# Moving index and rounding steps of an expert router from GpSimd to ScalarE

### Which function is being tuned?

```python
sx, ix = jax.lax.top_k(sim[0], TOPK)
sy, iy = jax.lax.top_k(sim[1], TOPK)
all_scores = (sx[..., :, None] + sy[..., None, :]).reshape(b, n, H, TOPK * TOPK)
all_indices = (ix[..., :, None] * NUM_KEYS + iy[..., None, :]).reshape(b, n, H, TOPK * TOPK)
scores, pk = jax.lax.top_k(all_scores, TOPK)
indices = jnp.take_along_axis(all_indices, pk, axis=-1)
wd = down_embed[indices]
wu = up_embed[indices]
h = jnp.einsum('bnd,bnhkd->bnhk', x, wd)
h = gelu_new(h)
h = jax.nn.softmax(scores, axis=-1) * h
out = jnp.einsum('bnhk,bnhkd->bnd', h, wu)
```

### What was edited?

GpSimd's `decode` keeps only the pair sums; the scaling of one index and the conversion of both go to ScalarE (`indices_out`). GpSimd's `routed` keeps only two subtractions; the f16 weight, the division by 32, its rounding (by adding and taking off a large constant) and the high part go to ScalarE (`expert_parts`), with constants in a small tile `shift`. Two one-element products (`held_p`) are left out. On GpSimd `routed` moves from after subtraction 1 to after subtraction 4, and `decode` from after 3 to after 5. VectorE's index search of the next tile now waits for ScalarE's conversion (`s_ij`) instead of GpSimd's `s_dec`.

```diff
@@ decode (GpSimd)
-                pool.wait_ge(s_simu, m + 1)
-                nc.gpsimd.tensor_tensor(held_p[:], held_q[:], held_q[:], ALU.mult)
-                nc.gpsimd.tensor_scalar(ix[:], i8[:, 0:FH, :], float(KEYS), None, ALU.mult)
-                nc.gpsimd.tensor_copy(iy[:], i8[:, FH:QG, :])
-                pool.drain()
+                pool.wait_ge(s_ij, m + 1)
                 pairs(nc.gpsimd, code, ix[:], iy[:])
                 pool.drain().then_inc(s_dec, 1)
@@ routed (GpSimd)
-                pool.wait_ge(s_ec, m + 1)
-                pool.wait_ge(s_pf, m + 1)
-                reach(pool, s_rtp, m)
-                nc.gpsimd.tensor_tensor(held_p[:], held_q[:], held_q[:], ALU.mult)
-                nc.gpsimd.tensor_copy(rt[:, 2], pf[:].rearrange("p h k -> p (h k)"))
-                nc.gpsimd.tensor_scalar(eh[:], ecode[:], 1.0 / ELO, None, ALU.mult)
-                pool.drain()
+                pool.wait_ge(s_part, m + 1)
                 nc.gpsimd.tensor_tensor(rt[:, 3], pf[:].rearrange("p h k -> p (h k)"), rt[:, 2], ALU.subtract)
-                nc.gpsimd.tensor_scalar(eh[:], eh[:], -(ELO - 1) / (2.0 * ELO), ROUNDER, ALU.add, ALU.add)
-                pool.drain()
-                nc.gpsimd.tensor_scalar(eh[:], eh[:], -ROUNDER, None, ALU.add)
-                pool.drain()
-                nc.gpsimd.tensor_copy(rt[:, 0], eh[:])
-                nc.gpsimd.tensor_scalar(el[:], eh[:], float(ELO), None, ALU.mult)
-                pool.drain()
                 nc.gpsimd.tensor_tensor(rt[:, 1], ecode[:], el[:], ALU.subtract).then_inc(s_rt, 1)
@@ the period (GpSimd)
                 low(m, i, 1, left)
                 if left > 3:
                     sums(m + 3)
-                if left > 2:
-                    routed(m + 2)
-                low(m, i, 2, left)
-                low(m, i, 3, left)
-                if left > 3:
-                    decode(m + 3)
-                for j in range(4, AG):
+                for j in range(2, AG):
                     low(m, i, j, left)
+                    if j == 4 and left > 2:
+                        routed(m + 2)
+                    if j == 5 and left > 3:
+                        decode(m + 3)
@@ ScalarE
+            def indices_out(m):
+                act.wait_ge(s_simu, m + 1)
+                reach(act, s_dec, m)
+                nc.scalar.activation(ix[:], i8[:, 0:FH, :], ACT.Copy, scale=float(KEYS))
+                nc.scalar.activation(iy[:], i8[:, FH:QG, :], ACT.Copy).then_inc(s_ij, 1)
+
+            def expert_parts(m):
+                act.wait_ge(s_ec, m + 1)
+                reach(act, s_rt, m)
+                reach(act, s_rtp, m)
+                nc.scalar.activation(e1[:], ecode[:], ACT.Identity, bias=shift[:, 0:1], scale=1.0 / ELO).then_inc(s_e1, 1)
+                act.wait_ge(s_pf, m + 1)
+                nc.scalar.activation(rt[:, 2], pf[:].rearrange("p h k -> p (h k)"), ACT.Copy)
+                act.wait_ge(s_e1, m + 1)
+                nc.scalar.activation(e2[:], e1[:], ACT.Identity, bias=shift[:, 1:2]).then_inc(s_e2, 1)
+                act.wait_ge(s_e2, m + 1)
+                nc.scalar.activation(rt[:, 0], e2[:], ACT.Identity, bias=shift[:, 2:3])
+                nc.scalar.activation(el[:], e2[:], ACT.Identity, bias=shift[:, 3:4], scale=float(ELO)).then_inc(s_part, 1)
@@ the period (ScalarE)
                     high(m, i, j)
+                    if left > 2 and j == 3:
+                        expert_parts(m + 2)
+                    if left > 3 and j == 4:
+                        indices_out(m + 3)
                     if left > 3 and j == 5:
                         softmax_exp(m + 3)
@@ index search (VectorE)
-                    reach(dve, s_dec, m)
+                    reach(dve, s_ij, m)
```

More of the change, by code:

```diff
@@ L1313, in experts @@
         held_i = sb("held_i", [P, 1])
-        held_p = sb("held_p", [P, 1])
-        held_q = sb("held_q", [P, 1])
         s8 = sb("s8", [P, QG, TOPK])
@@ L1330, in experts @@
         ecode = sb("ecode", [P, FH * TOPK])
-        eh = sb("eh", [P, FH * TOPK])
+        e1 = sb("ea1", [P, FH * TOPK])
+        e2 = sb("ea2", [P, FH * TOPK])
+        shift = sb("shift", [P, 4])
         el = sb("el", [P, FH * TOPK])
@@ L1363, in experts @@
         s_dec = sem("e_dec")
+        s_ij = sem("e_ij")
+        s_e1 = sem("e_e1")
+        s_e2 = sem("e_e2")
+        s_part = sem("e_part")
+        s_shift = sem("e_shift")
         s_ohc = sem("e_ohc")
@@ L1504, in low @@
                 nc.gpsimd.tensor_tensor(gp[i][:, 1, :, ts], gh[i][:, j], gp[i][:, 0, :, ts], ALU.subtract).then_inc(s_gl, 1)
-            nc.gpsimd.memset(held_q[:], 1.0)
-            pool.drain()
+            for k, value in enumerate((-(ELO - 1) / (2.0 * ELO), ROUNDER, -ROUNDER, -ROUNDER * ELO)):
+                nc.gpsimd.memset(shift[:, k:k + 1], value)
+            pool.drain().then_inc(s_shift, 1)
             for m in range(2):
@@ L1586, in _ @@
                 similar(1, 1, side)
+            act.wait_ge(s_shift, 1)
             softmax_exp(0)
+            indices_out(0)
+            expert_parts(0)
             pad(0)
@@ L1592, in _ @@
             softmax_exp(1)
+            indices_out(1)
             turned(0, 0)
@@ L1597, in _ @@
                 similar(3, 1, side)
+            expert_parts(1)
             pad(1)
             softmax_exp(2)
+            indices_out(2)
             def period(m, it, i, first, left):
```

### What does the profiler show before the change?

How to read it: one execution, slowest core, us unless ns; L and a number is a source line. 1 busy time by engine, 2 the same in 40 slices (tenths; PEclk the granted TensorE clock), 3 DMA queues, 4 the chain that set the end, 5 groups by cost and what they waited for, 6 DMA issues and landing times.

```text
span 3222.8 us, 105016 instructions
## 1 busy us (share of the span) xinstructions
PE 2912.0 (90%) x39299; PEld 2091.5 (65%) x39299; DVE 2871.4 (89%) x8365; ACT 1608.2 (50%) x2421; POOL 2254.3 (70%) x2961
## 2 busy tenths in 40 slices
PE   5888888888888756599999999999999999999999
PEld 2333444344343335378888888888888888888888
DVE  4889898889898846599999999999999999999996
ACT  3333333333433222366666656666666666666664
POOL 4889999989998810366666666666666666676664
PEclk8899999899999876699999999999999999999999
DMA  4233323333222221000000000000000000000000
GB/s 148 83 102 105 94 89 94 98 94 104 94 88 89 79 61 52 17 19 19 21 22 23 17 21 22 22 18 21 22 22 17 21 22 22 17 21 22 22 15 15
DMA packets 118569, 157.74 MB, mean 49 GB/s; under 512 B 15168, under 2 KB 82656, under 8 KB 117568
## 3 DMA queue, kind: packets, MB, share of 16 engines
q1 hardware_dynamic: 118208, 152.10, 15.5%
HBM read 105.92 MB, written 33.55 MB: 43 GB/s over the span
## 4 chain that ended last, share of the span: by engine, by line
DVE 43%; DVEq 8%; issue 6%; PE 2%; POOL 0%; POOLq 0%
DVE uh L1795 8%; DVE stage L1808 8%; DVE i L1737 6%; DVEq L1799 4%; DVE vl L1798 4%; DVE s L1728 4%; DVE vl L1800 3%; DVE ecode L1776 3%; DVE pos L1751 2%; DVE vl L1801 1%; DVEq L1746 1%; DVE top L1745 1%; DVE ey L1815 1%; DVEq L1765 1%; PE ps_o L1686 0%
## 5 line engine op out<-in xcount | busy, mean ns | idle before, releaser
L1504 POOL TENSOR_TENSOR gp<-stage,gp 128x512 f16<-128x512 f32 x512 | 592.2, 1162 | 543.8 <-DVE uh L1795 295.1
L1661 PE MATMUL ps_h<-ext,down_t 128*128 128x128 f16 x4096 | 716.6, 220 | 0.6 <-ACT stage L1570 0.6
L1662 PE MATMUL ps_h<-ext,down_t 128*128 128x128 f16 x4096 | 715.2, 220 | 0.0
L1663 PE MATMUL ps_h<-ext,down_t 128*128 128x128 f16 x4096 | 715.1, 220 | 0.0
L404 POOL TENSOR_TENSOR prod<-state,q_s 128x512 f32<-128x512 f32 x512 | 643.5, 1269 | 91.9 <-DVE state L708 91.4
L873 PE MATMUL o_ps<-prod,red 128*128 128x512 f32 x1024 | 567.5, 639 | 107.3 <-DVE og L638 105.4
L1686 PE MATMUL ps_o<-up_s,gp 128*128 128x256 f16 x2048 | 559.0, 273 | 26.4 <-POOL gp L1504 23.9
L1579 ACT ACTIVATE gp<-stage 128x512 f16<-128x512 f32 x512 | 321.2, 627 | 519.3 <-DVE stage L1808 519.1
L1688 PE MATMUL ps_o<-up_s,gp 128*128 128x256 f16 x2048 | 558.4, 273 | 0.0
L1687 PE MATMUL ps_o<-up_s,gp 128*128 128x256 f16 x2048 | 558.4, 273 | 0.0
L708 DVE TENSOR_TENSOR_SCAN state<-fb,carry,kv 128x512 f32<-128x512 f32 x320 | 401.1, 1267 | 48.4 <-POOL prod L404 38.0
(11 more groups left out here) (228 smaller groups left out, 5657.2 us busy)
## 6 DMA issues: line engine op xcount, KB each, us to landing
v_d<-v_dram SPq DMA_DIRECT2D x192, 256.0 KB
v_s<-v_p SPq DMA_DIRECT2D x192, 64.0 KB, 2.0
x_in<-in_L_attn_x SPq DMA_DIRECT2D x16, 512.0 KB, 4.0
v_dram<-v_f SPq DMA_DIRECT2D x16, 512.0 KB, 3.1
x_res<-in_L_attn_x SPq DMA_DIRECT2D x16, 512.0 KB, 6.0
x2t_dram<-x2t SPq DMA_DIRECT2D x16, 512.0 KB, 3.5
x_dram<-x SPq DMA_DIRECT2D x16, 512.0 KB, 4.4
exs<-x2t_dram SPq DMA_DIRECT2D x64, 128.0 KB, 2.2
```

The costliest lines, as they stand in the source:

```text
L1504: nc.gpsimd.tensor_tensor(gp[i][:, 1, :, ts], gh[i][:, j], gp[i][:, 0, :, ts], ALU.subtract).then_inc(s_gl, 1)
L1661: nc.tensor.matmul(out_k, down_t[:, 0, c, l, :], xt[i][:, 0, c, :], start=c == 0, stop=False)
L1662: nc.tensor.matmul(out_k, down_t[:, 0, c, l, :], xt[i][:, 1, c, :], start=False, stop=False)
L1663: last = nc.tensor.matmul(out_k, down_t[:, 1, c, l, :], xt[i][:, 0, c, :], start=False, stop=c == EG - 1)
```

### How long did it take before?

| | before |
|---|---|
| median of three runs | 3224.24 us (3223.76 to 3224.33) |
| profiled execution | 3224.59 us, span 3222.8 us |
| TensorE (PE) busy | 2912.0 us, 90% |
| VectorE (DVE) busy | 2871.4 us, 89% |
| ScalarE (ACT) busy | 1608.2 us, 50% |
| GpSimd (POOL) busy | 2254.3 us, 70% |
| chain that ended last | DVE 43%, DVEq 8%, issue 6%, PE 2% |

### Faster or slower?

Faster: a run takes 1.1% less time than it did.

| | before | after |
|---|---|---|
| median | 3224.28 us | 3188.54 us (3185.91 to 3191.06, 4 runs) |
| ratio, 95% interval | | 0.9887 [0.9875, 0.9900] |
| span of the profiled execution | 3222.8 us | 3186.1 us |
| start of one tile's output operation to the next, mean of 57 in the loop | 29.22 us | 28.73 us |

The change makes the kernel 35.7 us faster. The direction was forecast; the size was forecast at 25 us, and the range ended at 3189 us, 0.5 us above the measurement.

What follows compares the result with a forecast made beforehand. The prediction took VectorE to bound the expert loop by a little, with TensorE bounding after the change. TensorE's wait gives 26 us, less 1 us for longer chains in the first two tiles: 3199 us, between 3189 and 3214 us.

Steps and rivals of the forecast that it cites:

- VectorE bounds by a little and TensorE is just behind: Expert loop before the change: VectorE busy 1167 us of 1200 us and setting the pace by a little, TensorE busy 1185 us.
- VectorE gets 1.9 us a tile back and comes to 27.3 us: Expert loop: without collisions with GpSimd subtractions, VectorE loses 0.98 + 0.89 = 1.9 us a tile, to some 27.3 us.
- TensorE gives back only its wait: Expert loop: TensorE then bounds; 0.36 us on some 61 full tiles is 22 us, at 0.5 us 31 us; taken 26 us.
- ScalarE gets seven activations: Expert loop: seven small activations at 0.35 us, about 2.5 us a tile with some 10 us free, should delay no matrix product.
- the last term of the sum: First two tiles of the expert loop: longer chains between engines cost 1 us, given back from the gain.
- TensorE's floor: Expert loop: once VectorE is relieved, TensorE bounds, so only its wait, 0.36 us a tile, comes back.
- the entry term: First two tiles of the expert loop: 1 us of the gain given back for longer chains between engines.
- The rival that GpSimd's last subtraction and its hand-over to TensorE set the old pace: Expert loop, from an experiment's forecast: leaving out 3.55 us of TensorE's products a tile gives about 3030 us; no chance stated.

### Why was the prediction right in its direction and short in its size?

The main cause. Before, VectorE set the loop's pace, 29.2 us a tile: with 3.55 us of TensorE's products left out of every tile of the old kernel, the period stayed at 29.21 us. Part of VectorE's time was collisions with GpSimd: the profile showed a one-hot of 2.20 us that takes 1.22 us alone, and a product of 1.32 us that takes 0.43 us alone, each started under a GpSimd subtraction that came late because routing and decode stood ahead of it. With the change both are at 1.23 and 0.43 us. TensorE, which needs about 28.7 us a tile, then set the pace, and the period fell by only 0.49 us, to 28.73 us. That is 27.8 of the 35.7 us; 5 us more came at the loop's entry, before the first output.

Point by point:

- VectorE bounds by a little and TensorE is just behind: right. The chain that ended last went from 43% VectorE to 55% TensorE, and TensorE's idle time in 1200 us from 14.6 us to 1.2 us.
- VectorE gets 1.9 us a tile back and comes to 27.3 us: nearly. With 3.55 us of TensorE's work left out in both kernels, so that VectorE sets the pace in both, the periods are 29.21 and 27.57 us, a difference of 1.64 us. VectorE's busy time in the full kernels fell by 1.95 us a tile; in the changed kernel without these products the low one-hots (`low_hot`) run into GpSimd more than in the full changed kernel (654 ns on the mean against 572 ns, four a tile, 0.33 us). The forecast also left a collision out of its sum: the subtraction `ex` on VectorE, 0.50 us before and 0.23 us after.
- TensorE gives back only its wait, 0.36 us a tile by its modelled ends and perhaps 0.5 us, 26 us in all: the mechanism was right, and the size nearly: 0.49 us over 57 intervals is 27.8 us. The higher of the two figures was nearer, and starts would have shown it: in 41 tiles before, the step from the last hidden product to the first combining product behind that wait was 0.57 us on the mean, and it is 0.06 us after. 1.6 us of the 27.8 us come from the first interval alone; the 56 after it fell by 0.47 us each.
- ScalarE gets seven activations, 2.5 us a tile, and has room for them: right. ScalarE's busy time rose by 1.82 us a tile, and in 1200 us of the loop TensorE waited for none of it. VectorE does wait there for ScalarE's exponential, 0.82 us a tile, but with TensorE's work cut that wait is gone; it is slack that TensorE's pace leaves.
- The step that failed was the last term of the sum, 1 us given back for longer chains between engines in the first two tiles. The entry became shorter, not longer. From the first load of the expert part to the first output the two traces show 129.46 us before (from 1288.79 to 1418.25) and 124.51 us after (from 1285.84 to 1410.35), 4.95 us less. 0.7 us of this lies ahead of the first one-hot, 0.95 us between the first one-hots of tiles 0 and 1, 1.8 us between those of tiles 1 and 2, and 1.5 us from there to the first output. The last three stretches took 21.63, 27.08 and 11.92 us in the changed kernel, and 21.64, 27.06 and 11.91 us in the changed kernel with TensorE's work cut: TensorE does not bound them, so VectorE's whole saving counts. It has not yet its full load there: of the 96 products a tile that combine the experts, none stand in the first of the three stretches and some 55 in the second. The first interval between outputs is still 27.61 us, as with less TensorE work (27.58 us); the next is 28.85 us. Why TensorE's pace shows only from there on was not settled. The forecast applied TensorE's floor to a stretch that did not have it, and added a cost that is not there: 1 us more was put down, and 5 us less was measured.
- The rest of the difference between the two spans, 36.7 us in all: 1.0 us in the last six intervals, and 2.95 us ahead of the first load of the expert part, in code that the change does not touch. Other kernels of this study, changed or not, reached that load between 1285.4 and 1287.7 us, so the 2.95 us are taken for scatter of the profiled pair; no effect of the change is shown in them. Such scatter also decides on which side of 3189 us, the end of the range, the time comes out: single runs of the changed kernel took 3185.9 to 3191.1 us. The sign of the entry term does not hang on it.

Where the gain comes from. With the scaling, rounding and conversions on ScalarE but GpSimd's old order the kernel took 3187.7 us, as much as the full change (3188.5 us). With the new order alone and all operations left on GpSimd it took 3234.0 us, 10.7 us more than before: the longer routing made VectorE's normalisation wait 0.70 us a tile, and other operations collided. So the shift is what made it faster, and the new order is only good with the shift. It does free VectorE further, by 0.98 us a tile (28.55 against 27.57 us, measured with TensorE's load cut), but TensorE hides that.

Left open: the two one-element GpSimd products that the change drops were not taken out alone. They took 1.19 and 1.18 us in the loop before, where each runs beside a one-hot, but 0.19 us each with the new order alone, where they do not. So most of their time before was the collision itself, and an operation in their place would probably have waited as long; that was not run. The rival that GpSimd's last subtraction and its hand-over to TensorE set the old pace fell when 3.55 us of TensorE's products were left out of every tile of the old kernel and the period did not move.

### What carries over to other kernels?

Where two engines are both near full, price a relief of the first by the second's idle time in that stage, from starts and not only from modelled ends, and then go through the entry and the end of the loop by themselves: here the second engine did not bound the entry, and the whole relief counted there. An operation that runs long at one place and short at another can be a sign of a collision; the remedy that worked here was fewer operations on the colliding engine, and moving them alone only moved the collisions. To see what a change is worth to the engine it was made for, cut the other engine's work in both kernels.

### What did the runs show of the hardware that was not expected?

- A two-input VectorE operation on 64 elements a partition, 0.24 us alone, took 1.17 us under a GpSimd subtraction: the stretch goes by what is left of the GpSimd operation, not by the VectorE operation's own size. With 1.11, 1.04, 0.66 and 0.41 us left of a subtraction, the one-hot, the weight product, the `low_hot` operation and `ex` of the kernel before ran 0.99, 0.90, 0.54 and 0.27 us longer.
- With 0.44 us less work a tile TensorE stopped for 0.3 to 0.9 us once in each loop of two tiles, with no releaser in the profile and no semaphore wait in the program, so 11 us came back instead of 27 us.
